# First graph attention: row spreading in transpose mode, lone-row products in bf16, and normalisation moved off VectorE

## What was changed

`spread_rows` sets the transpose mode on its products. The lone flags are written three times side by side in bf16 and spread by bf16 products to three partitions; ScalarE copies them in place of VectorE. `sumV` is split once, in chunk 0, into three bf16 pieces on three partitions (`split_sum`), so that the product with the lone row is a bf16 product over three partitions. For all chunks but the last, ScalarE multiplies the output by the reciprocal into `scaled`, and GpSimd adds that to X in one operation when it reaches tile 13 of the next chunk; the last chunk is finished on VectorE as before. In the plan, conversions and counts come 1.5 steps earlier, the reciprocal keeps its place, the outputs come 1.3 steps after it, and the statistics 7 steps later.

```diff
--- before.py
+++ after.py
@@ -354,8 +354,10 @@
     LAG = 4
     LEAD = 4
     U = NC * NT
-    STATS = 10
+    STATS = 17
     AHEAD = 5
+    PARTS = 3
+    JOINED = 13
     TURNED = range(4, 26, 3)
     NP_, NTU = NT - len(TURNED), len(TURNED)
 
@@ -374,8 +376,12 @@
         R = k.sb(ctx, "gat_rows", [P, 2, CW], F32)
         above = k.sb(ctx, "gat_above", [P, CT, BUCKETS], F32)
         m4 = k.sb(ctx, "gat_m4", [P, 4, CT], F32)
-        ecol = k.sb(ctx, "gat_ecol", [P, CT], F32)
-        erow = k.sb(ctx, "gat_erow", [1, 2, CW], F32)
+        ecol = k.sb(ctx, "gat_ecol", [P, CT, PARTS], BF16)
+        erow = k.sb(ctx, "gat_erow", [PARTS, 2, CW], BF16)
+        piece = k.sb(ctx, "gat_piece", [PARTS, PARTS, D + 1], BF16)
+        left = k.sb(ctx, "gat_left", [PARTS, PARTS, D + 1], F32)
+        sum3 = k.sb(ctx, "gat_sum3", [PARTS, D + 1], BF16)
+        scaled = k.sb(ctx, "gat_scaled", [P, CT, D], F32)
         rd = k.sb(ctx, "gat_rd", [P, CT], F32)
         pr = k.ps(ctx, "gat_pr", [P, 2, CW])
         pl = k.ps(ctx, "gat_pl", [P, CW])
@@ -386,6 +392,7 @@
         logits, masked = k.sem("gat_logits_done"), k.sem("gat_masked")
         bank_logits, bank_masked = k.sem("gat_bank_logits"), k.sem("gat_bank_masked")
         probs, used, out_done, out_moved = k.sem("gat_probs_done"), k.sem("gat_probs_used"), k.sem("gat_out"), k.sem("gat_out_moved")
+        split, joined = k.sem("gat_split"), k.sem("gat_joined")
 
         def chunk_plan(c):
 
@@ -393,11 +400,12 @@
             for j in range(NT):
                 plan += [(j, "exp", c, j), (j + LAG, "values", c, j)]
                 plan += [(j - 2.4, "logit", c, j), (j - 1.2, "mask", c, j)] if j in TURNED else [(j - LEAD, "logit", c, j)]
-            plan += [(NT - 1 + LAG + 0.3, "finish", c, 0), (NT - 1 + LAG + 3.8, "finish_out", c, 0)]
+            plan += [(NT - 1 + LAG + 0.3, "finish", c, 0), (NT - 1 + LAG + 3.8, "invert", c, 0), (NT - 1 + LAG + 5.1, "finish_out", c, 0)]
             plan += [(NT - 1 + LAG + STATS, "stats", c, 0)]
             for q in range(QN):
-                plan += [(q * PJ - 42.5, "convert", c, q), (q * PJ - 42.5 + AHEAD + 0.5, "count", c, q)] if c >= 1 else []
+                plan += [(q * PJ - 44.0, "convert", c, q), (q * PJ - 44.0 + AHEAD + 0.5, "count", c, q)] if c >= 1 else []
             plan += [(-6.5 if c else -11, "choose", c, 0), (-3.6 if c else -5.6, "spread", c, 0), (-3.9, "rows", c, 0), (0.2, "alone", c, 0), (1.1, "alone_out", c, 0)]
+            plan += [(2.9, "split", c, 0)] if c == 0 else []
             return [(at_ + c * NT, *rest) for at_, *rest in plan]
 
         plan = sorted((p for c in range(NC) for p in chunk_plan(c)), key=lambda p: p[0])
@@ -413,6 +421,10 @@
             def _(pool):
                 for u in range(U):
                     c, j = divmod(u, NT)
+                    if j == JOINED and c >= 1:
+                        x = k.X[:, (c - 1) * CT:c * CT]
+                        pool.wait_ge(out_moved, c * CT)
+                        pool.tensor_tensor(x, x, scaled[:], ALU.add).then_inc(joined, 1)
                     if j in TURNED:
                         continue
                     pool.wait_ge(logits, added_by(c, j))
@@ -445,11 +457,10 @@
                     ch.link(dve.tensor_scalar(F, count, g.grid[:, 0:1], g.grid[:, 1:2], ALU.mult, ALU.add))
                     ch.link(dve.tensor_tensor(z, F, f1, ALU.add))
                     ch.link(dve.scalar_tensor_tensor(out=M, in0=z, scalar=SLOPE, in1=z, op0=ALU.mult, op1=ALU.max))
-                    dve.tensor_scalar(ecol[:], count, 0.5, None, ALU.is_lt).then_inc(chosen, 1)
+                    dve.tensor_scalar(ecol[:], count.unsqueeze(2).broadcast_to([P, CT, PARTS]), 0.5, None, ALU.is_lt).then_inc(chosen, 1)
                     dve.tensor_tensor(z, f1, M, ALU.subtract).then_inc(chosen, 1)
                     dve.scalar_tensor_tensor(out=F, in0=f1, scalar=SLOPE, in1=M, op0=ALU.mult, op1=ALU.subtract).then_inc(chosen, 1)
-                    dve.wait_ge(chosen, 3 * c + 1)
-                    dve.tensor_copy(k.lone[:, c * CT:(c + 1) * CT, 0], ecol[:]).then_inc(steps, 1)
+                    dve.tensor_scalar(k.lone[:, c * CT:(c + 1) * CT, 0], count, 0.5, None, ALU.is_lt).then_inc(steps, 1)
 
                 def logit(c, j):
 
@@ -469,18 +480,31 @@
                     dve.scalar_tensor_tensor(out=L[:, u % LS], in0=pr[:, c % 2], scalar=g.f2s[:, 1, j:j + 1], in1=R[:, c % 2],
                                              op0=ALU.add, op1=ALU.max).then_inc(logits, 1)
 
-                def alone_out(c):
-
-                    dve.wait_ge(spread, 2 * c + 2)
-                    if c >= 2:
-                        dve.wait_ge(out_done, c - 1)
-                    dve.tensor_copy(erow[:, c % 2], pl[0:1]).then_inc(alone_in, 1)
-
-                def finish(c):
+                def split_sum():
+
+                    ch = Chain(dve, split)
+                    whole = g.sumV[0:PARTS]
+                    ch.link(dve.tensor_copy(piece[:, 0], whole))
+                    ch.link(dve.tensor_tensor(left[:, 0], whole, piece[:, 0], ALU.subtract))
+                    ch.link(dve.tensor_copy(piece[:, 1], left[:, 0]))
+                    ch.link(dve.tensor_tensor(left[:, 1], left[:, 0], piece[:, 1], ALU.subtract))
+                    ch.link(dve.tensor_scalar(left[:, 2], piece[:, 0], k.ident[0:PARTS, 0:1], None, ALU.mult))
+                    ch.link(dve.scalar_tensor_tensor(out=left[:, 2], in0=piece[:, 1], scalar=k.ident[0:PARTS, 1:2], in1=left[:, 2],
+                                                     op0=ALU.mult, op1=ALU.add))
+                    ch.link(dve.scalar_tensor_tensor(out=sum3[:], in0=left[:, 1], scalar=k.ident[0:PARTS, 2:3], in1=left[:, 2],
+                                                     op0=ALU.mult, op1=ALU.add))
+
+                def invert(c):
 
                     dve.wait_ge(out_done, c + 1)
+                    if c >= 1:
+                        dve.wait_ge(out_moved, c * CT)
                     dve.reciprocal(rd[:], po[:, c % 2, :, D]).then_inc(rsteps, 1)
-                    dve.wait_ge(rsteps, c + 1)
+
+                def finish_last():
+
+                    c = NC - 1
+                    dve.wait_ge(rsteps, NC)
                     for t in range(CT):
                         xt = k.X[:, c * CT + t]
                         dve.scalar_tensor_tensor(out=xt, in0=po[:, c % 2, t, 0:D], scalar=rd[:, t:t + 1], in1=xt,
@@ -493,12 +517,17 @@
                         convert(c, i)
                     elif what == "choose":
                         choose(c)
-                    elif what == "alone_out":
-                        alone_out(c)
-                    elif what == "finish_out":
-                        finish(c)
+                    elif what == "split":
+                        split_sum()
+                    elif what == "invert":
+                        invert(c)
+                    elif what == "finish_out" and c == NC - 1:
+                        finish_last()
                     elif what == "stats":
-                        dve.wait_ge(out_moved, (c + 1) * CT)
+                        if c < NC - 1:
+                            dve.wait_ge(joined, c + 1)
+                        else:
+                            dve.wait_ge(out_moved, NC * CT)
                         k.tile_stats(dve, range(c * CT, (c + 1) * CT))
 
             @block.scalar
@@ -511,6 +540,17 @@
                             act.wait_ge(logits, (c - 1) * NP_)
                             act.wait_ge(bank_logits, (c - 1) * NTU)
                         nc.scalar.activation(R[:, c % 2], pl[:], ACT.Copy).then_inc(rows_in, 1)
+                    elif what == "alone_out":
+                        act.wait_ge(spread, 2 * c + 2)
+                        if c >= 2:
+                            act.wait_ge(out_done, c - 1)
+                        nc.scalar.activation(erow[:, c % 2], pl[0:PARTS], ACT.Copy).then_inc(alone_in, 1)
+                    elif what == "finish_out" and c < NC - 1:
+                        act.wait_ge(rsteps, c + 1)
+                        if c >= 1:
+                            act.wait_ge(joined, c)
+                        for t in range(CT):
+                            nc.scalar.activation(scaled[:, t], po[:, c % 2, t, 0:D], ACT.Copy, scale=rd[:, t:t + 1]).then_inc(out_moved, 1)
                     elif what == "exp":
                         if j in TURNED:
                             act.wait_ge(bank_masked, turned_by(c, j))
@@ -533,14 +573,14 @@
                     for i, row in enumerate((pr[:, c % 2], pl[:])):
                         for t in range(CT):
                             mm = nc.tensor.matmul(row[:, t * P:(t + 1) * P], m4[:, 2 - i, t:t + 1].broadcast_to([P, P]), k.ident[:],
-                                                  start=(t == 0), stop=True, skip_group_check=True)
+                                                  start=(t == 0), stop=True, is_transpose=True, skip_group_check=True)
```

(6 more changed lines are left out.)

## The program it belongs to

```python
def _L0_gnn_ref(inlayer, inlayer2, adj_mat, W, b, w1, b1, w2, b2):
    h = inlayer2 @ W.T + b
    f1 = h @ w1 + b1
    f2 = h @ w2 + b2
    logits = f1[:, None] + f2[None, :]
    bias_mat = NEG_BIG * (1.0 - (adj_mat > 0).astype(jnp.float32))
    coefs = jax.nn.softmax(jax.nn.leaky_relu(logits, LEAKY_SLOPE) + bias_mat, axis=-1)
    vals = coefs @ inlayer
    return vals

x = x + _L0_gnn_ref(_layernorm(x, axis=-1), L0_gnn_inlayer2, adj, ...)
x = x + _L0_ffn_ref(_layernorm(x, axis=-1)[None], ...)[0]
...
```

## The kernel as it stood

| quantity | value |
|---|---|
| median of 3 runs | 1768.08 us |
| profiled execution, its own time | 1767.06 us |
| span of the slowest core in it | 1765.3 us |
| spans of all 8 cores | 1755.4 to 1765.3 us |
| TensorE busy | 1592.6 us (90%) |
| VectorE busy | 1313.8 us (74%) |
| ScalarE busy | 1124.5 us (64%) |
| GpSimd busy | 1184.0 us (67%) |
| mask addition on GpSimd (L420), mean of 192 | 1382 ns |
| the chunks' reciprocals (L482), first and last start | 111.9 and 383.5 us |

### One profiled run, no edit

How to read it: one execution, slowest core, us unless ns; L and a number is a source line. 1 busy time by engine, 2 the same in 40 slices (tenths; PEclk the granted TensorE clock), 3 DMA queues, 4 the chain that set the end, 5 groups by cost and what they waited for, 6 DMA issues and landing times. The chain is left out here.

```text
span 1765.3 us, 36847 instructions; the slowest of 8 cores (1755.4 to 1765.3 us)
## 1 busy us (share of the span) xinstructions
PE 1592.6 (90%) x13796; PEld 1024.8 (58%) x13796; DVE 1313.8 (74%) x2565; ACT 1124.5 (64%) x1937; POOL 1184.0 (67%) x984
## 2 busy tenths in 40 slices
PE   6799999988979899999999999999978799998972
PEld 6699999985444544454545454544545366666651
DVE  4798999866788687777777777776116788888864
ACT  3455555545857567888888888888866344444441
POOL 0588788844420467988898989898963366666660
PEclk9899999988989899999999999999999799999995
DMA  8766666301320123323232323231004000000000
GB/s 258 254 213 208 193 208 202 94 21 55 98 62 25 37 73 119 98 90 103 87 107 85 108 85 109 85 108 37 1 5 126 18 1 1 1 1 1 1 1 11
DMA packets 49786, 149.69 MB, mean 85 GB/s; under 512 B 9877, under 2 KB 14037, under 8 KB 49350
## 3 DMA queue, kind: packets, MB, share of 16 engines
q1 hardware_dynamic: 48934, 145.72, 26.3%
q0 software_dynamic: 672, 1.61, 0.4%
HBM read 141.86 MB, written 0.26 MB: 81 GB/s over the span
## 5 line engine op out<-in xcount | busy, mean ns | idle before, releaser
L1162 POOL TENSOR_TENSOR ga_probs_lo<-ga_probs,ga_probs_hi 128x512 f16<-128x512 f32 x512 | 629.2, 1238 | 148.7 <-ACT ga_probs_hi L1309 134.1
L1181 DVE CUSTOM_DVE_ANT_0 ga_junk<-ga_pm,ga_nm 128x1024 bf16<-128x1024 f32 x256 | 311.7, 1218 | 116.6 <-PE ga_pm L1363 113.1
L1305 ACT ACTIVATE ga_probs<-ga_pt 128x512 f32<-128x512 f32 x512 | 299.7, 585 | 85.1 <-PE ga_pt L1404 82.5
L1309 ACT ACTIVATE ga_probs_hi<-ga_probs 128x512 f16<-128x512 f32 x512 | 322.9, 631 | 48.0 <-ACT ga_probs L1305 1.1
L420 POOL TENSOR_TENSOR gat_logits<-gat_logits,gat_nm 128x512 f32<-128x512 f32 x192 | 261.2, 1382 | 110.8 <-DVE gat_logits L469 110.3
L1707 POOL TENSOR_TENSOR sa_probs_lo<-sa_probs 128x1024 f16<-128x1024 f32 (+2 forms) x192 | 216.8, 1142 | 124.2 <-ACT sa_probs L1833 123.7
L1833 ACT ACTIVATE sa_probs<-sa_pt 128x1024 f32<-128x1024 f32 (+15 forms) x256 | 159.6, 624 | 177.9 <-PE sa_pt L1778 176.4
L560 PE MATMUL gat_po<-gat_V,gat_probs 128*128 128x129 f32 x2048 | 263.6, 280 | 0.0
L560 PEld LDWEIGHTS gat_po<-gat_V,gat_probs 128*128 128x128 f32 x2048 | 247.9, 193 | 4.4 <-ACT gat_probs L521 1.3
L1404 PEld LDWEIGHTS ga_pt<-identb,ga_nm 128*128 128x128 bf16 x2048 | 158.9, 98 | 124.0 <-issue 2.8
L1416 PE MATMUL ga_poA<-ga_probs_hi,ga_V 128*128 128x512 f16 x512 | 195.3, 382 | 4.3 <-ACT ga_uA L1312 2.8
(11 more groups left out here) (365 smaller groups left out, 2853.3 us busy)
## 6 DMA issues: line engine op xcount, KB each, us to landing
gat_adj<-in_adjT SPq DMA_DIRECT2D x128, 512.0 KB, 4.9
ga_adj<-in_adj SPq DMA_DIRECT2D x128, 512.0 KB, 3.5
in2T<-in_inlayer2T SPq DMA_DIRECT2D x2, 1024.0 KB, 11.9
sa_KS<-sa_khi SPq DMA_DIRECT2D x16, 128.0 KB
sa_QS<-sa_qhi POOLq DMA_DIRECT2D x8, 128.0 KB, 3.6
sa_KS<-sa_klo SPq DMA_DIRECT2D x8, 128.0 KB
sa_causA<-in_causal_rows SPq DMA_DIRECT2D x1, 512.0 KB
sa_QS<-sa_qlo POOLq DMA_DIRECT2D x4, 128.0 KB, 4.0
```

Of the source, the lines that this page charges most:

```text
L1162: pool.tensor_tensor(Pl[:, n % HSL], Pr[:, n % PSL], Ph[:, n % HSL], ALU.subtract).then_inc(lows, 1)
L1181: dve.tensor_tensor_reduce(junk[:], pm[:, i % 2], NM[c % 2][:, q // 4, keys], 1.0, -2 * BIG, ALU.add, ALU.max, mx[:, c % 2, h, q // 4, q % ...
L1305: nc.scalar.activation(Pr[:, n % PSL], pt[:, n % 2], ACT.Exp).then_inc(probs, 1)
L1309: nc.scalar.activation(Ph[:, n % HSL], Pr[:, n % PSL], ACT.Copy).then_inc(highs, 1)
```

## Measured

Change in run time: +0.19%.

The changed kernel takes 1772.45 us (median of 19 runs), the kernel before 1768.23 us (19 runs): a ratio of 1.0019, 95% interval [1.0012, 1.0026]. It is slower by 0.19%, some 3 us. In some executions of nearly every kernel here the cores of one die run longer at a lower granted clock; the medians count these executions and the ratios leave them out. The profiled execution took 1776.64 us, with a span of 1774.8 us on its slowest core. It lies at the upper end of the changed kernel's executions, 18 of which took 1767.9 to 1776.6 us, where 17 of the kernel before took 1766.8 to 1769.5.

What follows compares the result with a forecast made beforehand. TensorE was taken to set the pace in the first attention, VectorE close behind; 8 chunks at about 2.3 us gave 18 us, so 1768 - 18 = 1750 us, range 1743 to 1760.

Steps and rivals of the forecast that it cites:

- the shift of the plan: Counts ending 1.5 steps earlier against the choice should take most of VectorE's 1.5 us wait in each chunk.
- The rival that was named: GpSimd, 34 us plus 1.4, sets the pace and TensorE's freed time turns idle: about 1769 us; same 0.06, slower 0.05.
- What TensorE saves: In each chunk of the first attention: spread, lone row and sum cost 0.7 + 0.8 + 1.0 = 2.5 us less.
- the spread takes half the time: Spreading the two rows in transpose mode, unpriced, estimated at half by half as many passes.
- 8 chunks at about 2.3 us is 18 us: First attention's whole gain: each of 8 chunks gets about 2.3 us shorter, so 1768 - 18 = 1750.
- VectorE did not get free: VectorE gives up copy, outputs and most of a wait, up to 3.3 us a chunk, reaching about 37 to 38.
- The move of the outputs to ScalarE and GpSimd: VectorE gives up four outputs, 1.13 us a chunk; ScalarE takes some 1.6 us more, GpSimd about 1.4, with slack.

## Afterwards

### Why the prediction was wrong

The forecast was 1750 us (1743 to 1760) from a kernel of 1768; measured were 1772.45.

**The main cause of the outcome.** The change is slower because its new plan makes TensorE stand still at the border of the chunks. It moves conversions and counts 1.5 steps ahead, and with them the first count of each chunk, to the very place of the choice of rows on VectorE that this count must wait for. TensorE works its queue in order, so the value products behind the count wait as well: 17.4 us over 6 borders, against 1.5 us before. The granted clock then drops from 1.00 to 0.50 at five of the six borders of the slowest core, and sixteen instructions of value products take 3.33 us in place of 2.03. With that one count put back 1.5 steps and all else of the change kept, the kernel took 1754.42 us in place of 1772.45; with the shift alone made on the kernel before, it took 1788.22 us in place of 1768.03. The shift costs 18 to 20 us, the new operations win 14 to 16, and the difference is the 3 to 4 us that were measured.

**The step that failed: the shift of the plan was booked as a gain.** The prediction took the 1.5 us that VectorE waited in each chunk for the last count, and let an earlier count take that wait away. It did: the wait is gone from the changed kernel. But the same shift moves the other end of the dependence too. The last count must be early for the choice, and the first count of the next chunk must be late for it, and both stand in one list with one offset. In the kernel before, the first count waits 0.26 us at a border, so it was placed just right and had no slack for 1.5 steps:

```profile
216.22 0.40 PE L633 MATMUL gat_pc<-gat_code,gat_nm 128*128 128x64 bf16 x8
...
216.46 2.03 PE L560 MATMUL gat_po<-gat_V,gat_probs 128*128 128x129 f32 x16
...
216.66 0.42 DVE L443 TENSOR_TENSOR gat_above<-gat_pc,gat_none 128x256 f32<-128x256 f32 x1 [1.41 <-PE gat_pc L633]
...
218.75 0.39 PE L633 MATMUL gat_pc<-gat_code,gat_nm 128*128 128x64 bf16 x8 [0.26 <-DVE gat_m L450]
```

This could have been read from the diff (-44 + 5 + 0.5 + 32 = -6.5, the choice's own number) and from that short wait in the trace. Nor did taking VectorE's wait away bring anything: the kernel with the new operations and the old plan, where VectorE still waits 7.5 us in 7 chunks, took 1754.26 us. The one with the earlier conversions and counts and only the first count put back has no such wait and took 1754.42; in it TensorE waits 6.7 us for the choice where it waited 1.6.

**Where the wait of 3 us comes from.** Between the last count of one chunk and the first of the next TensorE has two steps of value products, 1.9 to 2.0 us, before and after the change, since both counts moved together. The choice between them did not move. Before, VectorE starts it as the last count ends and needs 2.1 us, and TensorE waits 0.26. In the changed kernel the last count ends at 221.06 us, VectorE reaches the choice 2.6 us later, at 223.67, and TensorE's next count starts 2.45 us after that: 2.6 + 2.45 - 2.0 is the wait of 3.07. With the first count put back VectorE is just as late (2.6 us, from the end of the last count at 210.86 to 213.47), but TensorE has 3.8 us of products to do meanwhile, and waits 1.3.

**What the clock adds.** In the changed kernel the granted clock fell from 1.00 (2.4 GHz) to 0.50 (1.2 GHz) at the end of a standstill of 3.07 us; with the first count put back, waits of at most 1.3 us were left at this place, and the clock stayed up. The price of a drop can be estimated from the cores of the one profiled execution, which all wait 17.4 us. From its first copy of a spread row to its last, a core with two drops took 289.2 us and the slowest, with five, took 294.4. By that estimate a drop costs some 1.7 us and five cost some 9. With the first count put back the same stretch took 276.4 us, 18 us less, and TensorE waited 6.7 us in it in place of 17.4; so the waiting and the clock have about equal shares, and together they come to a little more than the 18. The Trainium skill, TensorE: Matmul & The Clock Gate, section "Why this matters for your kernels", warns of throughput drops from idle gaps between bursts of products; this trace agrees at five of the six borders of its slowest core, the shortest of these gaps being 2.04 us.

**The rival that was named was the wrong one.** The prediction's way to the other side was GpSimd, with an addition more, setting the pace at 1769 us. That the time landed near is chance. With the full addition kept and only the first count put back, the kernel took 1754.42 us; and with the old plan and GpSimd's addition cut to one column it took 1753.21, against 1754.26 with the full addition.

**What TensorE saves was sized rightly.** The forecast was 2.5 us a chunk. From the starts of the instructions, the two rows took 1.79 us to spread and take 0.87, the lone row 0.97 and now 0.31, the sum 1.09 and now 0.33: 2.34 us. The spread in the kernel before, up to the value products behind it:

```profile
219.95 1.06 PE L535 MATMUL gat_pr<-ident,gat_m 128*128 128x128 f32 x8
...
220.84 1.06 PE L535 MATMUL gat_pl<-ident,gat_m 128*128 128x128 f32 x8
...
221.74 1.06 PE L560 MATMUL gat_po<-gat_V,gat_probs 128*128 128x129 f32 x8
```

In transpose mode 8 instructions do what 16 did, and the spread takes half the time, as estimated. With the first count put back and the spread by plain products again, the kernel took 1760.17 us, 5.8 us more than with the transpose mode. The Trainium skill, TensorE: Matmul & The Clock Gate, section "PE-mode transpose", says that the full clock does not engage for this mode. No run here shows that: at the border at 268 us the eight instructions stand among value products, from 271.96 to 272.83 us, and the granted clock is 1.00 before, at and after them.

**"8 chunks at about 2.3 us is 18 us" was a little too much.** With all the new operations and the old plan the kernel took 1754.26 us, 13.8 less than the kernel before. 8 x 2.34 would be 18.7; but near the start of each chunk TensorE then waits for the first logits that VectorE writes to its PSUM bank, 10.1 us in all, where in the kernel before it waited 6.0, so 4.1 us of the saved work became idle time. The wait in the kernel before:

```profile
PE gat_pl L550 <- DVE gat_pl L464: 6.0, 6, 1.0
```

What would take that wait away was not tried.

**VectorE did not get free.** It was to fall to 37 or 38 us a chunk. With the old plan it is busy 39.80 us of a 41 us window (38.01 before); a chunk takes (332.1 - 56.7)/7 = 39.3 us there and 40.8 before, so that is 38.2 us a chunk against 37.8. It gave up a copy and four outputs, 1.8 us a chunk, but its conversions grew from a mean of 819 to 935 ns, 16 times 0.12 = 1.9 us a chunk. GpSimd's extra addition is only a part of that: with it cut the mean is 888 ns, and with the outputs back on VectorE, where GpSimd does the same operations as before the change, it is 899. What makes up the other 70 to 80 ns stays open. The Trainium skill, SBUF — State Buffer, section "SBUF: two separate sides", says that VectorE's two-port operations and GpSimd hold a shared pair of ports as an exclusive lock for a whole instruction; the conversions here fit that, at 0.67 us each at best and up to 1.6, but no run tested the lock by itself. The longer conversions cost no time that a run shows: with the outputs put back on VectorE, 1.1 us in a chunk (8.9 us for 32), the kernel took 1752.96 us against 1754.26. The move of the outputs to ScalarE and GpSimd, a good part of the diff, brings nothing that these runs can tell from zero. More work on VectorE, 1.1 us a chunk, cost nothing, and 0.92 us more on TensorE for the plain spread cost 5.8 us in 8 chunks, so TensorE and its waits set the pace although VectorE's busy share is the highest.

### What to carry to other kernels

When a plan gives one offset to a whole family of steps, check both ends of every dependence that crosses it: which step of the family must be early for something, and which must be late for something else. On an engine that works in order, an item that waits should stand behind all the work that could be done meanwhile; a wait of 0.26 us in the trace of before says that there is nothing to give away. And a change that joins several parts should be measured in parts: here a gain of 14 us lay under a loss of 18.

### What the runs showed of the hardware

A standstill of TensorE of 3.07 us was followed by some 3.4 us at a granted clock of 0.50, and so was one of 2.04 us; another, of 3.06 us, was not, and none of at most 1.3 us was. At half clock an instruction of the value products took 0.21 us in place of 0.13 (3.33 and 2.03 us for 16). The float32 spread of 128x128 blocks took 8 instructions and 0.87 us in transpose mode, and 16 and 1.79 us without. VectorE's conversion of 128x1024 int32 to bf16 ran between 0.67 and 1.6 us, and its mean moved between 819 and 935 ns from kernel to kernel: of that, 47 ns went with GpSimd's addition, and the rest has no shown cause.
